# Output projection of attention in float16 pairs instead of float32, with beginning and end reordered

**Profiler page.** How to read it: one execution, slowest core, us unless ns; L and a number is a source line. 1 busy time by engine, 2 the same in 40 slices (tenths; PEclk the granted TensorE clock), 3 DMA queues, 4 the chain that set the end, 5 groups by cost and what they waited for, 6 DMA issues and landing times.

```text
span 1162.9 us, 23008 instructions
## 1 busy us (share of the span) xinstructions
PE 1140.2 (98%) x8161; PEld 688.5 (59%) x8161; DVE 804.0 (69%) x1993; ACT 575.3 (49%) x954; POOL 668.5 (57%) x737
## 2 busy tenths in 40 slices
PE   5899999999999999999999999999999999999998
PEld 2466555665565665665665666665656666656565
DVE  7878887678788677677677777767767455554443
ACT  4545544444555655555555555555455554333332
POOL 4545444368387677668667668658656464332322
PEclk9999999999999999999999999999999999999999
DMA  5411210000000000000000000000000000000000
GB/s 182 130 56 55 73 51 1 1 1 2 1 1 2 1 2 2 1 1 1 2 1 1 1 1 2 10 10 1 1 2 5 15 2 1 1 19 1 1 1 19
DMA packets 10109, 19.25 MB, mean 17 GB/s; under 512 B 2192, under 2 KB 6800, under 8 KB 10000
## 3 DMA queue, kind: packets, MB, share of 16 engines
q1 hardware_dynamic: 10000, 17.80, 4.7%
HBM read 15.70 MB, written 2.10 MB: 15 GB/s over the span
## 4 chain that ended last, share of the span: by engine, by line
PE 89%; DVE 0%; issue 0%; DVEq 0%
PE YB L330 27%; PE G L311 26%; PE U L311 26%; PE S L490 2%; PE S L467 2%; PE S L397 1%; PE S L505 1%; PE S L441 1%; PE S L407 1%; PE S L449 1%; PE S L378 0%; PE S L435 0%; PE S L499 0%; PE S L386 0%; PE S L417 0%; PE S L330 0%
## 5 line engine op out<-in xcount | busy, mean ns | idle before, releaser
L1103 POOL TENSOR_TENSOR HS<-TS,HS 128x512 f16<-128x512 f32 x256 | 300.4, 1173 | 396.6 <-ACT HS L564 395.6
L311 PE MATMUL G<-XS,W 128*128 128x512 f16 x1536 | 376.3, 381 | 0.9 <-ACT XS L594 0.9
L330 PE MATMUL YB<-W,HS 128*128 128x256 f16 x3036 | 373.8, 273 | 3.3 <-DVE X L748 2.6
L311 PE MATMUL U<-XS,W 128*128 128x512 f16 x1536 | 375.0, 380 | 0.8 <-DVE W L833 0.8
L727 DVE SCALAR_TENSOR_TENSOR TS<-TS,G 128x512 f32<-128x512 f32 x256 | 175.2, 684 | 241.9 <-ACT TS L557 241.7
L330 PEld LDWEIGHTS YB<-W,HS 128*128 128x128 f16 x3036 | 289.9, 98 | 75.1 <-DVE X L748 5.9
L564 ACT ACTIVATE HS<-TS 128x512 f16<-128x512 f32 x256 | 161.0, 629 | 250.9 <-DVE TS L732 250.5
L557 ACT ACTIVATE TS<-G,TSC 128x512 f32<-128x512 f32 x256 | 175.5, 686 | 209.9 <-PE G L311 202.7
L311 PEld LDWEIGHTS U<-XS,W 128*128 128x128 f16 x1536 | 150.7, 98 | 183.8 <-issue 2.7
L311 PEld LDWEIGHTS G<-XS,W 128*128 128x128 f16 x1536 | 146.6, 98 | 134.8 <-issue 2.9
L732 DVE SCALAR_TENSOR_TENSOR TS<-TS,U 128x512 f32<-128x512 f32 x256 | 176.0, 687 | 29.6 <-DVE TS L727 2.3
(11 more groups left out here) (178 smaller groups left out, 840.4 us busy)
## 6 DMA issues: line engine op xcount, KB each, us to landing
room<-in_gate SPq DMA_DIRECT2D x4, 512.0 KB, 3.2
room<-in_up SPq DMA_DIRECT2D x4, 512.0 KB, 3.3
room<-in_down SPq DMA_DIRECT2D x4, 512.0 KB, 3.9
QKT<-in_gate SPq DMA_DIRECT2D x4, 512.0 KB, 3.8
QKT<-in_up SPq DMA_DIRECT2D x4, 512.0 KB, 3.4
QKT<-in_down SPq DMA_DIRECT2D x4, 512.0 KB, 4.1
out_y<-X SPq DMA_DIRECT2D x16, 128.0 KB, 1.7
X<-in_x SPq DMA_DIRECT2D x3, 512.0 KB, 5.8
```

Source lines behind the costliest of these rows:

```text
L311: mm = eng.matmul(bank[:, :], W[:, e, wl, jj, kk * I + m * P:kk * I + (m + 1) * P], flat(XS16[:, b % 2, xl, kk, :, :], 'cq'), start=q == 0 ...
L330: mm = eng.matmul(out, HS[:, j % 2, hl, kk, m * P:(m + 1) * P], W[:, e, wl, 2, kk * D:(kk + 1) * D], start=kk + hl + wl == 0, stop=kk == K ...
L1103: eng.tensor_tensor(HS[:, j % 2, 1, m, :], TS[:, k % 3, :], HS[:, j % 2, 0, m, :], ALU.subtract).then_inc(L['g_lo'].sem, 1)
```

**Old kernel.**

| | before |
|---|---|
| median of 3 runs | 1164.36 us (1163.97 to 1164.65) |
| profiled execution, its own time | 1165.05 us |
| its span | 1162.9 us |
| TensorE (PE) busy | 1140.2 us, 98% |
| weight loads (PEld) | 688.5 us, 59% |
| VectorE (DVE) | 804.0 us, 69% |
| GpSimd (POOL) | 668.5 us, 57% |
| ScalarE (ACT) | 575.3 us, 49% |

**Computes.**

```python
x = L0_attn_x                                   # (8, 256, 256) f32
x = x + 0.5 * ffn(layernorm(x), router_w, gate_w, up_w, down_w)
x = x + attn(layernorm(x), Wq, bq, Wk, bk, Wv, bv, Wo, bo, q_gain)
x = x + 0.5 * ffn(layernorm(x), router_w, gate_w, up_w, down_w)

# ffn: 8 experts, weights (512, 256) and (256, 512), top-p router
for e in range(8):
    out += (silu(x @ gate_w[e].T) * (x @ up_w[e].T)) @ down_w[e].T * w[:, e:e + 1]

# attn: 16 heads of 16, 4 key heads, causal, rms-normed and rotated q and k
out = einsum('bhqk,bhkd->bqhd', softmax(attn), v).reshape(b, s, d)
return einsum('bsd,ed->bse', out, Wo) + bo
```

**Change tried.** Wo is scaled by a power of two and split into a float16 pair like the other weights (it is loaded later, with Wq). The attention's output per item is split into a float16 pair: a copy on ScalarE (`act_oh`) and a difference on GpSimd (`pool_ol`). Its scale comes from a static bound (largest |weight| times a constant, plus the largest bias) and is put into the column of ones beside V, so that the division by the sum applies it. Per tile TensorE makes 4 float16 transposes and 6 float16 matmuls where 2 float32 transposes and 2 float32 matmuls stood, and `dve_op` multiplies by the constant that takes the scales back. The reciprocal and the multiplication in each weight scale become one integer subtraction. Slots and orders in the beginning move, and the last four products are made two and two.

```diff
-PREP = [-99, 0, 8, 24, 36, 47, 58, 72, 83]
+PREP = [-99, 0, 8, 24, 32, 46, 62, 76, 83]
...
-FTP0 = (3, 3, 6, 6)
+FTP0 = (3, 5, 5, 7)
...
-ROUTE_FIRST = (3, 11, 112, 162)
+ROUTE_FIRST = (2, 8, 112, 162)
-O_STEP = {'ot': 2, 'mm': 2, 'ad': 3}
+O_STEP = {'ot': 1, 'mm': 1, 'ad': 3}
-W_FIRST = {'mx': 1, 'wt': 2, 'wr': 4, 'wb': 5, 'sc': 5, 'hi': 6, 'lo': 6}
+X_FIRST = {'xn': (0, 0, 0, 0), 'xh': (1, 1, 1, 1), 'xl': (0, 1, 2, 5)}
+W_FIRST = {'mx': 0, 'wt': 0, 'wr': 4, 'wb': 4, 'sc': 5, 'hi': 7, 'lo': 7}
...
-        TAIL = (YB, S0, S1, S2)
+        TAIL = (S0, S1, S2, YB)
...
-            elif ks[0] == 0:
+            elif bank is YB:
                 eng.wait_ge(*L['v_y'].at(NK - 5, 'y'))
...
+            for q in range(2 * KD):
+                o = flat(O16[:, t // 2 % 2, t % 2, q // KD, :, :], 'hc')
+                mm = eng.transpose(S2[:, :].bitcast(F16)[:, q * P:(q + 1) * P], o[:, q % KD * P:(q % KD + 1) * P], ident16[:, :])
...
             for k in range(KD):
-                mm = eng.transpose(S2[:, k * P:(k + 1) * P], o[:, k * P:(k + 1) * P], ident[:, :])
...
-                mm = eng.matmul(S2[:, D:2 * D], OT[:, k, :], WO[:, k, :], start=k == 0, stop=k == KD - 1)
+                for ol, wl in ((0, 0), (0, 1), (1, 0)):
+                    mm = eng.matmul(S2[:, D:2 * D], OT16[:, ol, k, :], WO16[:, wl, k, :], start=q == 0, stop=q == 3 * KD - 1)
+                    q += 1
...
+        def act_oh(eng, i):
+            eng.wait_ge(*L['v_pv'].at(i, 'ob'))
+
+            eng.wait_ge(*L['p_op'].at(max(2 * (i // 4) - 3, -1), 'tp'))
+            eng.wait_ge(*L['p_w'].at(E, 'wb'))
+            eng.activation(O16[:, i // 4 % 2, :, 0, i % 4, :], flat(RD[:, i % 2, :, :], 'gc').rearrange('p (t c) -> p t c', t=2), ACT.Copy).then_inc(L['a_oh'].sem, 1)
...
+        def pool_ol(eng, i):
+            eng.wait_ge(*L['a_oh'].at(i, 'oh'))
+            eng.tensor_tensor(O16[:, i // 4 % 2, :, 1, i % 4, :], flat(RD[:, i % 2, :, :], 'gc').rearrange('p (t c) -> p t c', t=2), O16[:, i // 4 % 2, :, 0, i % 4, :], ALU.subtract).then_inc(L['g_ol'].sem, 1)
...
-            eng.reciprocal(SCW[:, e % 2, :], PEW[:, :]).then_inc(lane.sem, 1)
+            eng.tensor_scalar(SCW[:, e % 2, :].bitcast(I32), PEW[:, :].bitcast(I32), -1.0, SC_BITS, ALU.mult, ALU.add).then_inc(lane.sem, 1)
...
-            eng.wait_ge(*lane.at(e, 'rc'))
-            eng.tensor_scalar(SCW[:, e % 2, :], SCW[:, e % 2, :], 2.0 ** WTOP, None, ALU.mult).then_inc(lane.sem, 1)
...
             act_fc(eng, 0)
+            act_fc(eng, 1)
             act_w(eng, 0, 0)
-            for f in range(1, BT):
-                act_fc(eng, f)
+            act_fc(eng, 2)
             act_w(eng, 0, 1)
+            act_fc(eng, 3)
...
             dve_mx0(eng, 0)
-            for f in range(2):
-                dve_f_xn(eng, f)
+            dve_f_xn(eng, 0)
+            dve_f_xn(eng, 1)
             dve_wr0(eng, 0)
-            for f in range(2, BT):
-                dve_f_xn(eng, f)
+            dve_f_xn(eng, 2)
+            dve_mx0(eng, 1)
+            dve_f_xn(eng, 3)
             dve_scale0(eng, 0)
-            dve_mx0(eng, 1)
+            dve_f_stats(eng, 4)
             dve_wr0(eng, 1)
...
-            for ks in (range(KI - 1), range(KI - 1, KI)):
-                for m in range(BT):
-                    pe_y(eng, NK - BT + m, TAIL[m], ks)
+            pe_y(eng, NK - BT, TAIL[0], range(KI - 1))
+            pe_y(eng, NK - BT + 1, TAIL[1], range(KI - 1))
+            pe_y(eng, NK - BT, TAIL[0], range(KI - 1, KI))
+            pe_y(eng, NK - BT + 1, TAIL[1], range(KI - 1, KI))
+            pe_y(eng, NK - BT + 2, TAIL[2])
+            pe_y(eng, NK - BT + 3, TAIL[3])
```

More of the change, by code:

```diff
@@ L34 @@
 CF_C = 0.5 * 2.0 ** (3 - WTOP)
+SC_BITS = float(2 * 127 + WTOP << 23)
+V_C = 16.0 * D ** 0.5
+O_C = 2.0 ** (-WTOP)
 Q_C = 2.0 ** (-WTOP) / XS
@@ L96 @@
 MAXN = [MAXP.index((t, 3 if t % 2 else 1)) for t in range(NT)]
-OUTP = [FIRST + BATCH * (t // 2 + 1) + OUT[t % 2] for t in range(NT - 2)] + [ITEM[-1] + 9, ITEM[-1] + 13]
+OUTP = [FIRST + BATCH * (t // 2 + 1) + OUT[t % 2] for t in range(NT - 2)] + [ITEM[-1] + 11, ITEM[-1] + 15]
 FTP = [-99] * BT + list(FTP0) + list(FIRST_FTP)
@@ L101 @@
 TILE = [s - 4 - (f % 2 == 0 and f >= 3 * BT) for f, s in enumerate(FTP)]
+XN_AT, XH_AT, XL_AT = ([-99] * BT + list(X_FIRST[c]) + [s + F_STEP[c] for s in TILE[2 * BT:]] for c in ('xn', 'xh', 'xl'))
 ROUTE = list(ROUTE_FIRST) + [FIRST + BATCH * (2 * b + 2) + ROUTE_LATER for b in range(NB - 1)] + [FTP[-1] + 2]
@@ L203, in build @@
         RC = sb('RC', [P, 2 * G], F32)
-        RD = sb('RD', [P, 2 * G, HD], F32)
-        OB = sb('OB', [P, 2, 2, KVH, G * HD], F32)
-        OT = sb('OT', [P, KD, P], F32)
+        RD = sb('RD', [P, 2, 2 * G, HD], F32)
+        O16 = sb('O16', [P, 2, 2, 2, KVH, G * HD], F16)
+        ones3 = O16[0:3, 0, 0, 0, :, :].rearrange('p h c -> p (h c)').bitcast(F32)
+        OT16 = sb('OT16', [P, 2, KD, P], F16)
+        OSC = sb('OSC', [P, 3], F32)
+        OBD, PEO, CO = (OSC[:, c:c + 1] for c in range(3))
         GB = [ctx.enter_context(nc.psum_tensor(f'G{i}', [P, BLK], F32)) for i in range(2)]
@@ L495, in pe_op_tp @@
             s2_read(eng, s)
-            eng.wait_ge(*L['v_pv'].at(4 * (t // 2) + 3, 'ob'))
-            o = flat(OB[:, t // 2 % 2, t % 2, :, :], 'hc')
-            for k in range(KD):
-                mm = eng.transpose(S2[:, k * P:(k + 1) * P], o[:, k * P:(k + 1) * P], ident[:, :])
+            eng.wait_ge(*L['a_oh'].at(4 * (t // 2) + 3, 'oh'))
+            eng.wait_ge(*L['g_ol'].at(4 * (t // 2) + 3, 'ol'))
+            for q in range(2 * KD):
+                o = flat(O16[:, t // 2 % 2, t % 2, q // KD, :, :], 'hc')
+                mm = eng.transpose(S2[:, :].bitcast(F16)[:, q * P:(q + 1) * P], o[:, q % KD * P:(q % KD + 1) * P], ident16[:, :])
             mm.then_inc(L['p_op'].sem, 1)
         def pe_op_mm(eng, t):
+            if t == 0:
+                eng.wait_ge(*L['v_wq'].at(0, 'wl'))
             eng.wait_ge(*L['a_ot'].at(t, 'ot'))
+            q = 0
             for k in range(KD):
-                mm = eng.matmul(S2[:, D:2 * D], OT[:, k, :], WO[:, k, :], start=k == 0, stop=k == KD - 1)
+                for ol, wl in ((0, 0), (0, 1), (1, 0)):
+                    mm = eng.matmul(S2[:, D:2 * D], OT16[:, ol, k, :], WO16[:, wl, k, :], start=q == 0, stop=q == 3 * KD - 1)
+                    q += 1
             mm.then_inc(L['p_op'].sem, 1)
@@ L690, in act_slot @@
             for e in due(PREP, s, 10):
-                if e < E:
+                if e == E:
+                    act_wo(eng)
+                else:
                     act_w(eng, e, 1)
@@ L716, in act_slot @@
                 act_fc(eng, f + 2 * BT)
+            for i in due(ITEM, s, I_STEP['oh']):
+                act_oh(eng, i)
             for t in due(OUTP, s, O_STEP['ot']):
                 act_ot(eng, t)
-            for f in due(TILE, s, F_STEP['xh']):
+            for f in due(XH_AT, s):
                 act_fx(eng, f)
@@ L760, in dve_mx @@
             else:
-                eng.wait_ge(s_wq, 16 * 3)
-                raw = WQR
+                eng.wait_ge(s_wq, 16 * 4)
+                raw = (WQR, WOR)[j]
             if j == 0 and e > 1:
@@ L794, in dve_scale_q @@
             eng.wait_ge(*L['p_w'].at(E, 'wb'))
-            eng.tensor_scalar(MAW[:, 0:1], S1[:, P:P + 1], 1e-30, None, ALU.max).then_inc(lane.sem, 1)
+            eng.tensor_scalar(MAW[:, 0:2], S1[:, P:P + 2], 1e-30, None, ALU.max).then_inc(lane.sem, 1)
             eng.wait_ge(*lane.at(0, 'cl'))
-            eng.tensor_scalar(PEW[:, 0:1].bitcast(I32), MAW[:, 0:1].bitcast(I32), 2139095040, None, ALU.bitwise_and).then_inc(lane.sem, 1)
+            eng.wait_ge(s_ag, 8)
+            eng.tensor_scalar(PEO[:, :], MAW[:, 0:1], V_C, OBD[:, 0:1], ALU.mult, ALU.add).then_inc(lane.sem, 1)
+            eng.tensor_scalar(PEW[:, 0:2].bitcast(I32), MAW[:, 0:2].bitcast(I32), 2139095040, None, ALU.bitwise_and).then_inc(lane.sem, 1)
+            eng.wait_ge(*lane.at(0, 'bd'))
+            eng.tensor_scalar(PEO[:, :].bitcast(I32), PEO[:, :].bitcast(I32), 2139095040, None, ALU.bitwise_and).then_inc(lane.sem, 1)
             eng.wait_ge(*lane.at(0, 'pe'))
             eng.wait_ge(*L['a_w'].at(E - 2, 'sc2'))
-            eng.reciprocal(SCW[:, 0, 0:1], PEW[:, 0:1]).then_inc(lane.sem, 1)
+            eng.tensor_scalar(SCW[:, 0, 0:2].bitcast(I32), PEW[:, 0:2].bitcast(I32), -1.0, SC_BITS, ALU.mult, ALU.add).then_inc(lane.sem, 1)
             eng.tensor_scalar(QSC[:, :], PEW[:, 0:1], Q_C, None, ALU.mult).then_inc(lane.sem, 1)
-            eng.wait_ge(*lane.at(0, 'rc'))
-            eng.tensor_scalar(SCW[:, 0, 0:1], SCW[:, 0, 0:1], 2.0 ** WTOP, None, ALU.mult).then_inc(lane.sem, 1)
+            eng.wait_ge(*lane.at(0, 'po'))
+            eng.tensor_scalar(CO[:, :], PEO[:, :], PEW[:, 1:2], O_C ** 2, ALU.mult, ALU.mult).then_inc(lane.sem, 1)
+            eng.wait_ge(s_i2, 3)
+            ones = VS[:, :, :, :, VW - 1]
```

(102 more changed lines are left out.)

91 lines of the change are left out of this document (43 added, 48 removed), and 6 rows, old and new, of the table later.

**Forecast.** The prediction took TensorE to bound the kernel and summed output product 5.8, beginning 3.5 and end 0.9 us to 10.2 us, from 1164.4 to 1154.2 us, range 1149.5 to 1159.0 us.

**Effect.** About level: a run takes 0.49% less time than it did.

| | before | after |
|---|---|---|
| median of 5 runs each | 1164.30 us (1163.97 to 1164.65) | 1159.05 us (1157.10 to 1159.76) |
| ratio of after to before, 95% interval | | 0.9951 (0.9939 to 0.9962) |
| profiled execution, its own time | 1165.05 us | 1159.05 us |
| its span | 1162.9 us | 1157.2 us |
| TensorE busy | 1140.2 us | 1134.3 us |

The kernel became 5.25 us faster by the medians, and its executions lie 2.7 us apart where those of before lay 0.7 us apart.

The account below looks back on a forecast made before the run.

Parts of the forecast that it names:

- What bounds the kernel: Middle of the kernel: TensorE, busy 98% of the span, bounds it; time off its queue shortens the span almost one for one.
- Output product: Sixteen tiles: six float16 matmuls at 0.66 us replace a 0.95 us float32 product; with transposes 0.36 us per tile, 5.8 us.
- The transposes: Per output tile: four float16 transposes take 0.30 us where two float32 ones took 0.37 us.
- Copies and splits off the path: Output product: the new splits on ScalarE and GpSimd cost nothing if they come in time.
- a wait for the copy one slot after the transposes: Output product, opposing case: TensorE waits 0.8 us in 16 tiles, beginning loses 1.5 us, about 1172 us; given little, slower 0.03.
- Beginning: From 14 to 30 us: third chunk about 3 us earlier at higher clock, first G 1.5 us later; net gain 3.5 us.
- End: Last products: no 0.58 us wait for the YB bank, VectorE's last three additions no longer queue; gain 0.9 us.

**Why the forecast had the direction right and twice the size.**

**The outcome and its main cause.** Forecast were 10.2 us, from 1164.4 to 1154.2; measured were 5.25 us (1164.30 to 1159.05). The main cause of what was gained is the output product: made float16 alone, in the kernel before, it took the time from 1164.44 to 1160.26 us, 4.2 us. The end alone took it to 1163.19, 1.25 us. The reordered beginning alone left it where it was (1164.85 us, ratio 1.0002, interval 0.9993 to 1.0010). The three add up to 5.0 us of the 5.25 (4.18 + 1.25 - 0.41).

**What bounds the kernel.** The forecast said that in the middle the chain never leaves TensorE, so that what comes off TensorE's queue shortens the span one for one. That held. The sixteen products and their transposes lost 0.26 us each on TensorE, and the profile of the output product alone moves by 4.05 us across them, 0.25 us each.

**Output product: right mechanism, 5.8 us forecast, 4.2 us measured.** Two things were mis-sized. The float32 product was priced at 0.95 us from one place on the chain. From its own start to the start of the next work it holds TensorE for 0.94 or 0.95 us in seven of the sixteen tiles and for 0.86 or 0.87 us in the other nine, 0.90 us on average. The float16 product was right: forecast 0.66, measured 0.65 to 0.66 us. That makes 0.25 us per tile instead of 0.29. The transposes were forecast to save 0.07 us (0.37 less 0.30). They save 0.01: two float32 ones take 0.22 to 0.28 us from start to next work, four float16 ones 0.22 to 0.24. The 0.37 us of the chain held more than what they cost TensorE; in the kernel after the chain shows 0.33 us for the four float16 ones. The Trainium skill says that a true float32 product makes four passes through the array (FP8 and Floating Point Precision, section TensorE Precision Notes). The trace agrees: two float32 products of 256 columns take 0.90 us, 0.113 us for each of eight passes, and a float16 product of 256 columns takes 1.31 us / 12 = 0.109 us; so six stand for eight, and about a quarter is saved, not a third.

**Copies and splits off the path: right.** The forecast left ScalarE's copies and GpSimd's splits at no cost, and put little on a wait for the copy one slot after the transposes. No wait of TensorE for that copy is in the profile, and the kernel with the output product alone lost nothing elsewhere.

**Beginning: forecast 3.5 us, measured nothing. This is the step that failed.** It read TensorE's idle time and its low clock between 14 and 30 us as room that another order would fill. The first G did come later (by 1.9 us, forecast 1.5), and the third G did start 2.95 us earlier and at full clock. But the fourth G started only 1.32 us earlier than before, and the fifth 0.35 us later.

What holds the fourth G is a chain through four engines: VectorE normalises the second block and works on the chunks and the router's sums, ScalarE makes exponential and copies, GpSimd splits, TensorE turns the last tiles. In the six kernels that have the reordered beginning the fourth G starts 11.15 to 11.38 us behind VectorE's normalising of the second block, whether the first G starts at 13.89 or at 16.92 us. TensorE waits longest for VectorE there (1.84 us for the reduction of expert 0's down maxima), but last for GpSimd's split of the turned tile (0.64 us).

That VectorE was busy for 15.16 of the 16 us does not make it the limit there. With six reductions of weights halved, 3.2 us less work in all and two of them between the normalising and the fourth G, that G still started 11.37 us behind the normalising. Only from 33.6 to 54.3 us does the chain of the kernel after stay almost wholly on VectorE, and there the same kernel gained 0.5 us: 17.30 us from the fourth to the eighth G, against 17.82 and 17.84 in two kernels with full reductions whose fourth G ran at the same clock. Its median was 1.5 us under that of the kernel after, 0.9 to 1.3 us when executions of like clock are compared.

Three further costs were not in the forecast. Ahead of the fourth G TensorE now idles in one piece, and the G runs at the lower clock: six matmuls in 2.60 us at a granted clock of 0.51, against 1.46 us in other executions. That costs 1.1 to 1.3 us, in some executions and not in others. With the idle time filled by ten idle products the fourth G took 1.46 us and the clock stayed at 1.00; the median was 0.7 us lower, within the spread of single executions. At 51.8 us a VectorE operation of 32 elements starts beside a GpSimd operation of 2.12 us, takes 2.07 us, and TensorE waits 2.37 us for what stands behind it, where it had waited 1.46 us before. With that operation two slots later the kernel took 1157.43 us, 1.6 us less, and the stretch from chunk 5 to chunk 9 took 18.03 instead of 19.87 us. And between chunks 36 and 89 the moved slots lose 0.7 us, in the kernel after and in the one with the beginning alone. So some gain in the beginning was there, and was given back: by the clock, by a new meeting of two engines, and by the slots further on.

**End: forecast 0.9 us, measured 1.25 us.** The wait of 0.58 us for the bank is gone, and behind the last product VectorE has 0.48 us to do. Before, it worked until 1160.46 us, 0.9 us after the last product had been done at about 1159.6. About 0.3 us more lie between VectorE's last addition and the end of the span, 2.4 us before and 2.1 us after, which the forecast did not count.

**The range.** It reached up to 1159.0 us and the median is 1159.05, on its edge. It was too narrow on that side because the beginning's 3.5 us were a guess from idle time, with no chain behind it that says what ends that idle time.

**The spread.** The executions of the kernel after spread over 2.7 us, and most of that goes with the clock. The two with a mean granted clock of 1.000 took 1157.10 and 1158.04 us, the three below that 1159.05 to 1159.76. With the beginning alone on the kernel before, the four executions at 1.000 took 1162.59 to 1164.02 us and the seven below it 1164.13 to 1166.21, against a median of 1164.44 before. So the new beginning gains about 0.7 us where the clock holds and loses as much where it falls, and the median hides both.

**What stays open.** Why the clock holds in one execution and falls in the next isn't shown. Nor is the part of the up weights' load: its reduction started between 9.11 and 10.59 us in the five profiles with the new order ahead of the slots, in four of them after a wait for the load, but with the old order put back the spread was still 2.6 us. Nor is it shown why the kernel with the beginning alone loses 0.5 us between chunks 89 and 256, where only the slots inside the attention items were moved.

**What to carry to other kernels.**

Before idle time of the bounding engine is counted as a gain, follow the chain that ends it. Here it went through four engines ahead of the fourth G, and neither an earlier first G nor less VectorE work made it shorter; where it stayed on VectorE, less VectorE work did, by 0.5 us. An engine that is busy for 15 of 16 us need not be on the chain with all of that. Price a replaced instruction from its start to the start of the next work in every place where it stands, not from one place on the chain: here that took the term from 5.8 to 4.2 us. And make the parts of a change one by one: two of three parts held all of the gain in the medians, and the third added spread. Where single executions differ by more than the effect, sort them by granted clock before comparing.

**What the runs showed of the hardware.**

**A small VectorE operation can last as long as the GpSimd operation that it meets.** The router's weight operation, 128x32 with both inputs in SBUF, takes 0.19 us and took 2.07 us when it started 0.09 us into a GpSimd split of 2.12 us; a 3x3 product of two SBUF operands took 1.80 us in its stead when it was moved. Two scale operations of three elements each took 1.00 and 1.08 us beside GpSimd's operations in the kernel after:

```profile
35.73 2.12 POOL L1166 TENSOR_TENSOR W<-room,W 128x1024 f16<-128x1024 f32 x1 [2.00 <-ACT room L597]
...
35.57 1.21 DVE L802 TENSOR_REDUCE MXW<-room 128x1 f32<-128x1024 f32 x1
36.70 0.15 DVE L815 TENSOR_SCALAR MAW<-S 128x3 f32<-128x3 f32 x1
36.88 1.00 DVE L817 TENSOR_SCALAR PEW<-MAW 128x3 int32<-128x3 int32 x1
...
37.81 1.15 POOL L1162 TENSOR_TENSOR HS<-TS,HS 128x512 f16<-128x512 f32 x1
...
37.91 1.08 DVE L821 TENSOR_SCALAR SCW<-PEW 128x3 int32<-128x3 int32 x1
```

Each of the two ends where GpSimd's ends, and the operation at 36.70, which reads PSUM, took 0.15 us in the middle of the same GpSimd operation. The Trainium skill has this as a rule (SBUF — State Buffer, section Who interferes with whom): the two engines share one pair of SBUF ports, the first to start has it for its whole instruction, and VectorE needs it for two SBUF inputs, against a GpSimd instruction that reads SBUF, or in its two-port modes, while a `tensor_reduce` never contends. The traces agree: the reduction of 1024 SBUF columns at 35.57 took the 1.21 us that it takes elsewhere, beside the split of 35.73 us. Whether the scale operations ran in a two-port mode, no trace shows.

**The granted clock can fall ahead of one group of matmuls and not in the next execution.** In the kernel after TensorE was busy for 1.68 of the 4.4 us ahead of the fourth G, and the clock stood at 0.51, the lower of its two levels (1.2 GHz of 2.4), over the next 2.4 us. With the beginning alone it was busy for 2.90 of the same 4.4 us and the clock stayed at 1.00. The kernel after itself has executions of both kinds, two of five with a mean clock of 1.000. The Trainium skill gives 426.7 and 215.7 ns from start to start of 512-column products at the two levels (TensorE: Matmul & The Clock Gate, in its Part 1); here six take 2.44 us from the start of G to that of U, 0.41 us each, and 1.29 us, 0.216 us each, elsewhere. The second agrees; the first is a little short of the page's, in a stretch whose mean clock of 0.51 has a last piece at the full one.
